# Order and waits in the mlp stage of a decoder layer: a later wait for constants, products and loads in another order, the last drive before the smoothing

## What was changed

VectorE waits for the constants (du, du_bias, ab_bias) after slot 17's product and no longer at the stage's start. In the first group TensorE makes all 16 slots' gate and up, then all 16 outputs; the output weights are loaded behind all of the gate and up weights. In the last group the outputs of its first tile go between the slots, two behind, and no longer after them. GpSimd makes the last tile's drive ahead of the two smoothing products of the ffn's first tile.

```diff
--- before.py
+++ after.py
@@ -2219,6 +2219,8 @@
                 cols = slice(n * M // SLICES, (n + 1) * M // SLICES)
                 for dst, src in ((wg, w_gate), (wu, w_up)):
                     sp.dma_start(dst[:, :, cols], src[:, cols].rearrange("(c p) m -> p c m", p=P)).then_inc(gu_in[n], 16)
+            for n in range(SLICES):
+                cols = slice(n * M // SLICES, (n + 1) * M // SLICES)
                 sp.dma_start(wo[:, n * MC // SLICES:(n + 1) * MC // SLICES, :],
                              w_out[cols, :].rearrange("(c p) o -> p c o", p=P)).then_inc(wo_in[n], 16)
             w.load_consts(sp, du, du_bias, ab_bias)
@@ -2264,12 +2266,12 @@
                 nc.gpsimd.dma_start(nxt.wd_xb[:, FF // P + t, :], h2[t * P:(t + 1) * P, :]).then_inc(nxt.xb_in[t], 16)
             nc.gpsimd.dma_start(nxt.wd_xb[:, 0:FF // P, :], ffn_w[2].rearrange("(c p) d -> p c d", p=P)) \
                 .then_inc(nxt.w_in[2], 16)
+            drive(TILES - 1)
             for i in range(2):
                 pool.wait_ge(nxt.xb_in[0], 16)
                 pool.wait_ge(nxt.inv_in[i], 16)
                 nc.gpsimd.tensor_tensor(nxt.xs[:, i, :], nxt.wd_xb[:, FF // P, :], nxt.inv[:, i, :], ALU.mult) \
                     .then_inc(nxt.xs_ready, 1)
-            drive(TILES - 1)
 
         @block.tensor
         def _(pe):
@@ -2314,6 +2316,15 @@
                     last = out_of(g * GT + r, m)
                 last.then_inc(mt_used, 1)
 
+            def out_first(n):
+
+                m = n % MC
+                pe.wait_ge(mt_ready, n + 1)
+                if m == 0:
+                    pe.wait_ge(w.out_copied, LAST * GT)
+                    pe.wait_ge(w.ab_ready, LAST * GT)
+                return out_of(TILES - 2, m)
+
             for n in range(SLOTS):
                 if n == 18:
                     pe.wait_ge(w.consts_in, 48)
@@ -2323,15 +2334,17 @@
                     w.pe_delta(pe, t)
                 gate(n)
                 up(n)
-                if n >= OUT_LAG and n < LAST * MC + OUT_LAG:
+                if n == MC - 1:
+                    for early in range(MC):
+                        out(early)
+                if n >= MC + OUT_LAG and n < LAST * MC + OUT_LAG:
                     out(n - OUT_LAG)
+                if n >= LAST * MC + OUT_LAG:
+                    out_first(n - OUT_LAG)
 
             first, second = TILES - 2, TILES - 1
-            pe.wait_ge(w.out_copied, LAST * GT)
-            pe.wait_ge(w.ab_ready, LAST * GT)
-            for m in range(MC):
-                pe.wait_ge(mt_ready, LAST * MC + m + 1)
-                last = out_of(first, m)
+            for n in range(SLOTS - OUT_LAG, SLOTS):
+                last = out_first(n)
             last.then_inc(last_out, 1)
             pe.wait_ge(silu_ready, SLOTS)
             for m in range(MC):
@@ -2390,7 +2403,6 @@
 
         @block.vector
         def _(dve):
-            dve.wait_ge(w.consts_in, 48)
             sn = Steps(dve, norm_steps, 0, 0)
 
             def product(n):
@@ -2438,6 +2450,8 @@
 
             for n in range(SLOTS):
                 product(n)
+                if n == MC + OUT_LAG - 1:
+                    dve.wait_ge(w.consts_in, 48)
                 if n % MC == OUT_LAG - 1 and n > MC:
                     for r in range(GT):
                         copy_ab((n // MC - 1) * GT + r)
```

## The program it belongs to

```
gate = einsum('bli,oi->blo', g_in, mlp_in_w[0])     # H = 512 -> M = 2048
up   = einsum('bli,oi->blo', u_in, mlp_in_w[1])
y = silu(gate) * up
# rat_write(res, y, ...)
o_d = y @ wod_w.T                                   # 512 outputs, 8 of low rank
A_B = y @ wab_w.T + wab_b                           # 112
delta = softplus(o_d[..., H:] @ du_w.T + du_b)
A_neg = -softplus(A_logit); A_bar = exp(delta * A_neg)
B_bar = (A_bar - 1) / (A_neg - 1e-5) * B_proj
state = hs * A_full + out * B_full                  # "drive" is out times a coefficient
x = layernorm(x + state)
# ffn, its first step on each token tile
xs = x.astype(bfloat16) * inv_smooth                # then max, scale, round
```

## The kernel as it stood

| what | value |
|---|---|
| time, median of 3 | 2929.66 us |
| profiled execution, its own time | 2930.31 us |
| span in the profile | 2928.5 us |
| TensorE matmul busy | 2440.3 us (83%) |
| VectorE, ScalarE, GpSimd busy | 1482.6, 1142.4, 1123.5 us |
| TensorE busy from 1644 to 1696 us | 12.40 of 52 us, DMA share 0.97 |
| TensorE busy from 1696 to 2370 us | 666.32 of 674 us, DMA share 0.19 |
| TensorE busy from 2370 to 2450 us | 71.67 of 80 us, DMA share 0.50 |
| TensorE busy from 2450 to 2516 us | 2.45 of 66 us, DMA share 0.94 |

### One profiled run, no edit

How to read it: one execution, slowest core, us unless ns; L and a number is a source line. 1 busy time by engine, 2 the same in 40 slices (tenths; PEclk the granted TensorE clock), 3 DMA queues, 4 the chain that set the end, 5 groups by cost and what they waited for, 6 DMA issues and landing times. The chain is left out here.

```text
span 2928.5 us, 38271 instructions
## 1 busy us (share of the span) xinstructions
PE 2440.3 (83%) x14016; PEld 1567.9 (54%) x14016; DVE 1482.6 (51%) x2749; ACT 1142.4 (39%) x1867; POOL 1123.5 (38%) x735
## 2 busy tenths in 40 slices
PE   5999958888879999747666489999999984499997
PEld 4666635555544444325444367777777762245553
DVE  2555543334345555458788102444444455567775
ACT  1222214434414444325666302323232342477772
POOL 7656300000038788736446001121221223566651
PEclk9999978999979999967777689999999997799998
DMA  5333233121221211033342530122221229445534
GB/s 201 126 133 144 86 123 119 61 97 61 69 78 38 68 45 46 30 138 112 125 144 100 200 120 15 58 87 89 84 87 58 86 86 227 118 94 115 123 94 115
DMA packets 109924, 293.08 MB, mean 100 GB/s; under 512 B 13985, under 2 KB 63649, under 8 KB 86862
## 3 DMA queue, kind: packets, MB, share of 16 engines
q1 hardware_dynamic: 97582, 245.98, 23.5%
q0 software_dynamic: 12192, 45.09, 7.9%
HBM read 219.38 MB, written 92.64 MB: 107 GB/s over the span
## 5 line engine op out<-in xcount | busy, mean ns | idle before, releaser
L1727 POOL TENSOR_TENSOR e_drive<-e_od,e_coef 128x1536 f32<-128x1536 f32 x16 | 67.1, 4196 | 654.8 <-DVE e_coef L1708 654.8
L2401 DVE TENSOR_TENSOR ef_xs<-e_up_ps,e_silu 128x256 f32<-128x256 f32 x128 | 53.0, 424 | 466.7 <-issue 165.1
L2286 PE MATMUL e_gate_ps<-ef_inv,ef_wg 128*128 128x256 f32 x1024 | 249.6, 387 | 27.5 <-DMA ef_wu<-in_mlp_up 14.8
L2294 PE MATMUL e_up_ps<-ef_inv,ef_wu 128*128 128x256 f32 x1024 | 245.4, 383 | 24.8 <-DVE ef_xs L2401 24.8
L2300 PE MATMUL e_out_ps<-ef_wd_xb,ef_xs 128*128 128x512 f32 x512 | 262.8, 595 | 0.0
L1495 ACT ACTIVATE c_p<-c_s_ps 128x1024 f32<-128x1024 f32 (+1 forms) x160 | 150.2, 939 | 224.2 <-PE c_s_ps L1446 222.3
L2294 PEld LDWEIGHTS e_up_ps<-ef_inv,ef_wu 128*128 128x128 f32 x1024 | 197.2, 193 | 52.7 <-DVE ef_xs L2401 25.2
L2286 PEld LDWEIGHTS e_gate_ps<-ef_inv,ef_wg 128*128 128x128 f32 x1024 | 188.6, 194 | 61.3 <-issue 25.8
L1382 POOL TENSOR_TENSOR c_total<-c_total,c_p 128x1024 f32<-128x1024 f32 x96 | 200.1, 2085 | 13.0 <-ACT c_p L1495 4.0
L2352 ACT ACTIVATE e_silu<-e_gate_ps 128x256 f32<-128x256 f32 x128 | 46.3, 383 | 361.5 <-PE e_gate_ps L2286 333.3
L376 PE MATMUL a_fw<-a_xt,a_dft 128*128 128x256 f32 x768 | 172.8, 386 | 12.2 <-ACT a_sq L447 11.5
(11 more groups left out here) (262 smaller groups left out, 5163.4 us busy)
## 6 DMA issues: line engine op xcount, KB each, us to landing
a_xf<-in_x_twice SPq DMA_DIRECT2D x16, 1024.0 KB, 6.1
a_xl<-in_x_twice SPq DMA_DIRECT2D x16, 1024.0 KB, 7.9
h<-a_xn SPq DMA_DIRECT2D x16, 1024.0 KB, 10.2
b_x<-h SPq DMA_DIRECT2D x16, 1024.0 KB, 7.1
d_hs<-h SPq DMA_DIRECT2D x16, 1024.0 KB, 6.4
hs<-d_hs SPq DMA_DIRECT2D x16, 1024.0 KB, 7.1
e_hs<-hs SPq DMA_DIRECT2D x16, 1024.0 KB, 4.9
e_res<-h SPq DMA_DIRECT2D x16, 1024.0 KB, 4.8
```

What stands on the lines that cost most here:

```text
L1727: self.nc.gpsimd.tensor_tensor(out, od, coef, ALU.mult).then_inc(self.drive_ready, 1)
L2286: last = nc.tensor.matmul(gate_ps[n % 2][:, 0:N], wg[:, c, m * P:(m + 1) * P], y[:, g % 2, c, :], start=(c == 0), stop=(c == HC - 1))
L2294: last = nc.tensor.matmul(up_ps[n % 2][:, 0:N], wu[:, c, m * P:(m + 1) * P], y[:, g % 2, HC + c, :], start=(c == 0), stop=(c == HC - 1))
```

## Measured

Run time went down by 0.93%.

The changed kernel takes 2901.75 us (median of four runs, 2899.99 to 2902.77) against 2929.28 us for the kernel before beside it: ratio 0.9907, 95% interval 0.989 to 0.9925. That is faster by 27.5 us, where 43.5 us were forecast; the range of 2875 to 2899 us was missed.

The account below looks back on a forecast made before the run. The prediction took TensorE to set the mlp stage's pace except at its two ends; 26.5 us at the start plus 17 at the end gave 43.5, so 2929.7 - 43.5 = 2886 us, range 2875 to 2899.

Parts of the forecast that it names:

- TensorE's pause: Start of the mlp stage: TensorE idles 24.79 us for a buffer VectorE hasn't read; moving VectorE's wait saves 24.8 us.
- its slow restart: After that idle time, eight matmuls take 3.58 us where the eight before took 1.89; 1.7 us saved.
- The order of loads and outputs in the first group: First group: sixteen outputs move behind slot 15, same work in another order, their weights there long before; no gain counted.
- The last group's interleaving: Last group: outputs between slots fill ScalarE silu waits, 12.7 us in three; little gain expected at the end.
- the weight loads some 3 us late: Last group: slots run longer with outputs between them, so the ffn weight loads start perhaps 3 us later.
- the smoothing: Stage's end: GpSimd's smoothing, 8.11 us from 2483.87, perhaps 3 us later, becomes the other end of the stage.
- The end of the stage: Last drive put ahead of GpSimd's smoothing: 17 us counted for this end.
- VectorE's shorter chain: Stage's end: VectorE idles 19.20 us for the last drive; with the drive first, its chain shortens by about 19.
- The time that it gave for a slower kernel: TensorE waits 24.8 us for weights, interleaved outputs push smoothing 14 us beyond the old end: about 2940 us; slower: 0.01.

## Afterwards

### Why the prediction was right at the start of the stage and wrong at its end

**The main cause of the gain: VectorE no longer waits for constants that it doesn't need yet.** The prediction counted 24.8 us of TensorE's pause and 1.7 us of its slow restart, 26.5 us. Measured, the last group begins 26.8 us earlier (the transpose of the low-rank part ahead of it at 2317.89 and not at 2344.69). With that wait moved alone, and all else as before, the kernel took 2902.5 us, against 2901.75 with the whole change. Before, TensorE's granted clock was 0.50 (1.2 GHz) in the stage's first 3.7 us of matmuls, 1.00 (2.4 GHz) from 1665.5 to 1671 us, and 0.53 on average in the 3.5 us after the pause; in the changed kernel it was 0.50 in those 3.7 us and 1.00 from 1665 to 1696 us. Without the pause the first group has one slow start and not two.

**The order of loads and outputs in the first group: no gain of its own.** The prediction gave it none, and said that the output weights would be there in time. With loads and outputs in their old order, and VectorE's wait moved, TensorE had no wait for them either.

**The last group's interleaving: direction right, cost too small, and its way to the end missed.** The prediction expected little of the filled silu waits (they fell from 12.7 to 5.5 us) and the weight loads some 3 us late. They are late by 26.8 - 22.5 = 4.3 us: the first one starts at 2399.06 and not at 2421.54. The prediction let this delay reach only the smoothing. With the last group's old order and the rest of the change kept, the ffn started 4.64 us earlier, counted from the mlp stage's first matmul, and the kernel took 2895.86 us.

**The end of the stage: the step that failed.** The prediction counted 17 us, on the ground that after VectorE's shorter chain only the smoothing could end the stage. About 1.5 us came of it: the ffn starts 28.35 us earlier, and 26.8 of these are the first group's. (By the prediction's own terms the smoothing would have ended at 2483.87 + 8.11 + 3 = 2495.0, 15.7 us ahead of VectorE's old end, so the 17 us were 1.3 too many even so. The time that it gave for a slower kernel, 14 us beyond the old end, is likewise 2943.7 us and not 2940. Neither slip explains the miss.) The engines' work moved nearly as it said: VectorE's last work ended at 2510.70 before and ends at 2466.85 now, 43.85 us earlier. Of that the stage's end kept 28.4 us. Followed along SyncE, which stores VectorE's last tile, the rest is lost at two places:

- GpSimd's drain at the end of its block, an instruction that waited until the transfers that GpSimd had under way had landed. The ffn's down weights landed at 2506.0 before, 9 us ahead of the stage's end, so it cost nothing. Now they land at 2486.2, and the engines leave at 2487.0, though SyncE was done at 2476.0. The time from SyncE's end to the ffn's start grew from 0.8 to 11.0 us, which is 10.2 us. With both of GpSimd's drains there taken out (the second together with its barrier), the kernel took 2890.77 us, and the stage was 11.05 us shorter. With the first one alone taken out nothing was gained, because the second, in the barrier behind it, took 9.75 us until the same landing.
- The last store now runs beside the down weights, and SyncE waits 8.7 us for it where it waited 3.5: 5.2 us. With the last drive alone moved it waited 8.7 us as well, and 3.5 us with VectorE's wait alone moved, where the store was issued after the landing. So a store under way with these loads takes longer. The loads take longer too: from GpSimd's first weight load to the landing of the down weights its queue moved 13.63 MB both before and after, in 84.5 and in 87.1 us, while SyncE's queue moved 6.29 and 7.34 MB, one tile more. That the reason is the shared DMA engines is argued and not shown. The Trainium skill, in "DMA: Bandwidth & Descriptors", section "Queues, rings and completion order", says that each DMA engine takes turns between the queues that have work for it, which agrees with a store that takes 5.2 us longer beside a running load.

43.85 - 10.2 - 5.2 = 28.4 us, the gain at the ffn's start (2515.37 to 2487.00). While the drain is there SyncE's longer wait costs nothing by itself, as SyncE is done 10 us ahead of the drain's end; those 5.2 us are what stays lost once the drains are out. Put together from single parts the gain is about the same: the wait alone gave 27.6 us and the last drive alone 4.8 us, the interleaving took 4.6 us, together 27.8 us of the 28.35.

So the gain was forecast from the engines' own work, and a transfer with no reader in the stage was left out, although its landing (2506.0) could be read from the trace of before. 2506.0 was a floor for the stage's end, 9 us below it, and everything that the tail could gain beyond 9 us had to bring that landing forward too. It came 19.8 us earlier: GpSimd's first weight load started 22.5 us earlier, and from there to the landing of the down weights, the last of its three, it took 87.1 us and not 84.5. That first load starts right behind GpSimd's own work on an earlier tile (which ends at 2399.1), 11 us after the last gate matmul had read the old weights (its end was at 2387.7). GpSimd's turn, and not the old weights' last use, set when the loads began; no run moved the loads ahead of that work.

### What to carry to other kernels

Before a chain at the end of a stage is shortened, look for what else must be over there: drains, barriers and the landings behind them, with no engine busy on them. The distance from the next of these to the stage's end is all that the shorter chain can give. In this kernel a wait for several constants cost 26.8 us at the start of a stage, and moving it towards the first instruction that reads them was nearly the whole gain. Whatever starts long transfers that the stage's end waits for (here GpSimd's work ahead of them) deserves to come early more than work that merely fills another engine's pauses: the interleaving filled some 7 us of pauses and cost 4.6 us at the end.

### What the runs showed of the hardware that was not expected

- A drain of GpSimd lasted until the transfers that GpSimd had issued had landed, in each of the six kernels that kept one at the stage's end; it ended 0.1 to 0.4 us behind the down weights' landing. In the changed kernel its record is 24.7 us long, the first 9.1 of them beside GpSimd's own last products; with the first drain taken out the second took 9.75 us, and 41 ns in the changed kernel, where all had landed. SyncE's drains took 7 ns each time; its own stores had landed by then.
- GpSimd's three weight loads of 4096 KB and two tiles of 512 KB are best timed as one stream. From the first issue to the last landing they took 84.5 us before and 84.4 with VectorE's wait alone moved, 87.0 to 87.2 us in the four kernels where the last store ran beside them and the ffn hadn't begun, and 90.0 us where the ffn had begun too. The last load alone shows 47.3 to 55.7 us from its issue, which holds its wait behind the others: a 512 KB tile issued ahead of it, at about 2432.4 in the changed kernel, was there for GpSimd only at 2461.68.
